# Second level of a block inverse moved from two to four quarters of the TensorE array

## The diff under test

At the second level heads 2 and 3 of a group keep the diagonal quarters, while heads 0 and 1 go through the two off-diagonal ones: their products come out in the other 64 partitions, so the turned inverse is needed there too. VectorE's two turns of 32 rows become one of 128 rows, and two ScalarE copies bring the turned blocks of heads 0 and 1 across. Results go to two PSUM banks instead of one, and the heads are taken in the order 0, 2, 1, 3, at the third level too.

```diff
+        def products1(k, e):
+            return slot4(k)[e][:, 0:64]
+        def updates1(k, e):
+            return slot4(k)[e][:, 64:128]
+        def pairs1(k, at):
+            return span4(k, 0, 2).rearrange("p (e c) -> p e c", e=2)[:, :, at:at + 64]
+        def across(k):
+            return [(m, m // 2, m % 2) for m in (0, 2, 1, 3)]
...
             def lower(k, lv):
...
-                for m, h, r, p in heads(k) if lv == 1 else ():
-                    for out_, rows, right in quarters(lv):
-                        last = pe.matmul(products(k, lv, out_)[right, w * m:w * m + w], ssm[rows, lv, m, right], inverse_of(k, lv)[rows, m, :], start=True, stop=True)
+                for m, e, p in across(k) if lv == 1 else ():
+                    for b, rows in enumerate(HALVES):
+                        put = rows if e else HALVES[1 - b]
+                        last = pe.matmul(products1(k, e)[put, w * p:w * p + w], ssm[rows, lv, m, rows], inverse_of(k, lv)[rows, m, :], start=True, stop=True)
...
             def update(k, lv):
...
                 if lv:
                     pe.wait_ge(ttw_set[lv - 1], k + 1)
+                    pe.wait_ge(ttu_set[lv - 1], k + 1)
...
-                for m, h, r, p in heads(k) if lv == 1 else ():
-                    turned = ttw[:, k % 2, m, :]
-                    for out_, rows, right in quarters(lv):
-                        last = pe.matmul(updates(k, lv, out_)[right, w * m:w * m + w], turned[right, right], xs[right, k % 2, w * m:w * m + w], start=True, stop=True)
+                for m, e, p in across(k) if lv == 1 else ():
+                    for b, rows in enumerate(HALVES):
+                        src, turned = (rows, ttw[rows, k % 2, m, :]) if e else (HALVES[1 - b], ttu[HALVES[1 - b], k % 2, 0, p, :])
+                        last = pe.matmul(updates1(k, e)[rows, w * p:w * p + w], turned, xs[src, k % 2, w * m:w * m + w], start=True, stop=True)
...
+            def copy_across(k):
+                act.wait_ge(ttw_set[0], k + 1)
+                if k >= 2:
+                    act.wait_ge(u_mm[1], k - 1)
+                for b, rows in enumerate(HALVES):
+                    last = act.copy(ttu[HALVES[1 - b], k % 2, 0, :, 32:64], ttw[rows, k % 2, 0:2, 32:64])
+                last.then_inc(ttu_set[0], 1)
...
                     keep_lower(k, 0)
+                    copy_across(k)
                     keep_lower(k, 1)
...
                 if lv == 0:
-                    dve.transpose(ttw[at[1], y, :, at[1]], xc1[at[1], y, :, :])
-                    dve.transpose(ttw[at[3], y, :, at[3]], xc1[at[3], y, :, :]).then_inc(ttw_set[0], 1)
+                    dve.transpose(ttw[:, y, :, own[1]], xc1[:, y, :, :]).then_inc(ttw_set[0], 1)
```

More of the change, by code:

```diff
@@ L192, in layer_kernel @@
         xt0 = sb("xt0", [P, 2, 4, 2, 64], scope=sL)
-        above_xt0 = sb("above_xt0", [P, 2 * H0 * P - 2 * 4 * 2 * 64 - 2 * 2 * 64], scope=sL)
-        ttu = sb("ttu", [P, 2, 2, 64], scope=sL)
+        above_xt0 = sb("above_xt0", [P, 2 * H0 * P - 2 * 4 * 2 * 64], scope=sL)
         rt_ = sb("rt_src", [P, 2, 8, P], scope=sL)
@@ L209, in layer_kernel @@
         tw = sb("tw", [P, 2, 4, P], scope=sT)
-        ttw = sb("ttw", [P, 2, 4, P], scope=sT)
+        ttw = sb("ttw", [P, 2, 4, 64], scope=sT)
+        ttu = sb("ttu", [P, 2, 2, 2, 64], scope=sT)
         ah = sb("ah", [P, 2, 4, P + DK], scope=sT)
@@ L466, in layer_kernel @@
         sqs_set = sem("sqs_set")
-        ttu_set = sem("ttu_set")
+        ttu_set = [sem(f"ttu_set{n}") for n in range(2)]
         ttw_set = [sem(f"ttw_set{n}") for n in range(LEVELS - 1)]
@@ L842, in chunk_pool @@
             pool.memset(ttw[:, :, :, :], 0.0).then_inc(zero_set, 1)
+            pool.memset(ttu[:, :, :, :, :], 0.0).then_inc(zero_set, 1)
             bs = Count(pool, bx_set)
@@ L952, in chunk_pe @@
             pe.wait_ge(lm_set, MASKS)
-            pe.wait_ge(zero_set, 5)
+            pe.wait_ge(zero_set, 6)
             def cols(bk, m, w=P):
@@ L1005, in lower @@
                         last = pe.matmul(products0(k, half_), ssm0[rows, :], inverse_of(k, 0)[rows, :, :].rearrange("p h c -> p (h c)"), start=True, stop=True)
-                for m, h, r, p in heads(k) if lv == 2 else ():
-                    last = pe.matmul(joined(k)[HALVES[m % 2], w * p:w * p + w], ssm[HALVES[0], lv, m, HALVES[1]], inverse_of(k, lv)[HALVES[0], m, :], start=True, stop=True)
-                for m, h, r, p in heads(k) if lv == 1 else ():
-                    for out_, rows, right in quarters(lv):
-                        last = pe.matmul(products(k, lv, out_)[right, w * m:w * m + w], ssm[rows, lv, m, right], inverse_of(k, lv)[rows, m, :], start=True, stop=True)
+                for m, e, p in across(k) if lv == 2 else ():
+                    last = pe.matmul(joined(k)[HALVES[e], w * p:w * p + w], ssm[HALVES[0], lv, m, HALVES[1]], inverse_of(k, lv)[HALVES[0], m, :], start=True, stop=True)
+                for m, e, p in across(k) if lv == 1 else ():
+                    for b, rows in enumerate(HALVES):
+                        put = rows if e else HALVES[1 - b]
+                        last = pe.matmul(products1(k, e)[put, w * p:w * p + w], ssm[rows, lv, m, rows], inverse_of(k, lv)[rows, m, :], start=True, stop=True)
                 last.then_inc(x_mm[lv], 1)
@@ L1020, in update @@
                         last = pe.matmul(updates0(k)[rows, :], xt0[:, k // 4 % 2, k % 4, half_, :], xs0[:, k % 2, 1 - half_, :], start=True, stop=True)
[L1021 to L1025, removed]
-                for m, h, r, p in heads(k) if lv == 1 else ():
-                    turned = ttw[:, k % 2, m, :]
-                    for out_, rows, right in quarters(lv):
-                        last = pe.matmul(updates(k, lv, out_)[right, w * m:w * m + w], turned[right, right], xs[right, k % 2, w * m:w * m + w], start=True, stop=True)
+                for m, e, p in across(k) if lv == 2 else ():
+                    turned = ttw[HALVES[1], k % 2, m, :] if e else ttu[HALVES[0], k % 2, 1, p, :]
+                    last = pe.matmul(closed(k, e)[:, w * p:w * p + w], turned, xs[HALVES[e], k % 2, w * p:w * p + w], start=True, stop=True)
+                for m, e, p in across(k) if lv == 1 else ():
+                    for b, rows in enumerate(HALVES):
+                        src, turned = (rows, ttw[rows, k % 2, m, :]) if e else (HALVES[1 - b], ttu[HALVES[1 - b], k % 2, 0, p, :])
+                        last = pe.matmul(updates1(k, e)[rows, w * p:w * p + w], turned, xs[src, k % 2, w * m:w * m + w], start=True, stop=True)
                 last.then_inc(u_mm[lv], 1)
@@ L1193, in keep_lower @@
                 if lv == 1:
-                    last = act.copy(xs[:, k % 2, 0:4 * (SUB << lv)], products(k, lv, 0))
+                    last = act.copy(xs[:, k % 2, 0:4 * (SUB << lv)].rearrange("p (e c) -> p e c", e=2), pairs1(k, 0))
                 if lv == 2:
@@ L1202, in copy_turned @@
                     act.wait_ge(u_mm[LEVELS - 1], k - 1)
-                act.copy(ttu[HALVES[0], k % 2, :, :], ttw[HALVES[1], k % 2, 0:4:2, HALVES[1]]).then_inc(ttu_set, 1)
+                act.copy(ttu[HALVES[0], k % 2, 1, :, :], ttw[HALVES[1], k % 2, 0:2, :]).then_inc(ttu_set[1], 1)
             def keep_factors(k):
@@ L1381, in keep_update @@
                 if lv == 1:
-                    last = dve.scalar_tensor_tensor(out=inverse_of(k, 2)[:, :, 0:w], in0=inverse_of(k, 1), scalar=halves[:, lv, 0:1],
-                                                    in1=updates(k, lv, 0).rearrange("p (h t) -> p h t", t=w), op0=ALU.mult, op1=ALU.subtract)
+                    last = dve.scalar_tensor_tensor(out=inverse_of(k, 2)[:, :, 0:w].rearrange("p (e q) t -> p e q t", e=2), in0=inverse_of(k, 1).rearrange("p (e q) t -> p e q t", e=2),
+                                                    scalar=halves[:, lv, 0:1], in1=pairs1(k, 64).rearrange("p e (q t) -> p e q t", t=w), op0=ALU.mult, op1=ALU.subtract)
                 if lv == 2:
-                    last = dve.tensor_scalar(tw[HALVES[1], k % 2, :, 0:w].rearrange("p (q e) t -> p e q t", e=2),
+                    last = dve.tensor_scalar(tw[HALVES[1], k % 2, :, 0:w].rearrange("p (e q) t -> p e q t", e=2),
                                              span4(k, 0, 2)[HALVES[1], :].rearrange("p (e c) -> p e c", e=2)[:, :, 0:128].rearrange("p e (q t) -> p e q t", t=w),
@@ L1395, in turn_inverse @@
                 at = [slice(2 * SUB * b, 2 * SUB * b + 2 * SUB) for b in range(4)]
+                own = at[0:2]
                 if lv == 0:
-                    dve.transpose(ttw[at[1], y, :, at[1]], xc1[at[1], y, :, :])
-                    dve.transpose(ttw[at[3], y, :, at[3]], xc1[at[3], y, :, :]).then_inc(ttw_set[0], 1)
-                else:
-                    dve.transpose(ttw[at[2], y, :, at[2]], xc1[at[2], y, :, :])
-                    dve.transpose(ttw[at[2], y, :, at[3]], xc2[at[3], y, :, 0:2 * SUB]).then_inc(ttw_set[1], 1)
```

(4 more changed lines are left out.)

## The computation

```python
def step(carry, x):
    S_f, S_s = carry
    S_f = fdt * S_f; S_s = sdt * S_s
    err_f = vt - einsum('bhk,bhkv->bhv', kt, S_f)
    err_s = vt - einsum('bhk,bhkv->bhv', kt, S_s)
    S_f = S_f + bt * kt[..., :, None] * err_f[..., None, :]
    S_s = S_s + bt * kt[..., :, None] * err_s[..., None, :]
    S_fc = cap(S_f + rf * S_s); S_sc = cap(S_s + rf * S_f)
    return (S_fc, S_sc), fg * (qt @ S_fc) + sg * (qt @ S_sc)
```

## The kernel as it stood

| | |
|---|---|
| median of 3 runs | 3078.35 us (3069.62 to 3081.05) |
| profiled execution | 3071.01 us, its span 3069.2 us |
| TensorE busy, whole span | 86% |
| VectorE / ScalarE / GpSimd busy | 75% / 52% / 45% |
| window 1500 to 1700 us, inside the loop | TensorE 196.97 us, VectorE 162.97, ScalarE 88.80, GpSimd 134.91; granted TensorE clock 1.00 |
| one turn of the loop (start of line 1029 to its next start: 1499.77, 1510.90) | 11.13 us |

### Its profile

One profiled execution on the slowest core, in us unless ns is written; L12 is line 12 of the kernel. 1 busy time (PEld: TensorE's weight loads), 2 busy tenths in 40 slices (PEclk: granted clock), 3 DMA queues, 4 the chain that ended last, 5 costly groups with the idle time before them and its releaser, 6 DMA issues. The chain is left out here.

```text
span 3069.2 us, 68844 instructions
## 1 busy us (share of the span) xinstructions
PE 2648.2 (86%) x24613; PEld 1773.4 (58%) x24613; DVE 2313.0 (75%) x4183; ACT 1602.5 (52%) x4014; POOL 1367.1 (45%) x2167
## 2 busy tenths in 40 slices
PE   0889996749999999999999999999573988888888
PEld 0654443637777777777777777777472932222223
DVE  8868887956868688786878878765786477877775
ACT  0459996853434444444444444444582645555555
POOL 1113233115756667676666757666555024211111
PEclk9989997978999999999999999999797979999999
DMA  2016656862242333224233322321684212111110
GB/s 63 1 69 241 242 246 250 251 193 45 41 89 67 61 70 81 55 61 88 67 61 70 81 53 63 81 67 49 239 275 141 76 32 39 25 28 25 22 22 28
DMA packets 459979, 288.37 MB, mean 94 GB/s; under 512 B 375251, under 2 KB 419859, under 8 KB 450835
## 3 DMA queue, kind: packets, MB, share of 16 engines
q1 hardware_dynamic: 450422, 254.56, 30.4%
q10 hardware_dynamic: 4608, 16.78, 1.8%
q0 software_dynamic: 4608, 12.59, 1.2%
HBM read 153.83 MB, written 129.99 MB: 92 GB/s over the span
## 5 line engine op out<-in xcount | busy, mean ns | idle before, releaser
L2535 DVE TENSOR_REDUCE mx<-banks 128x2 f32<-128x1024 f32 (+3 forms) x384 | 358.2, 956 | 106.7 <-PE banks L1979 84.3
L2240 ACT ACTIVATE probs<-banks 128x1024 f32<-128x1024 f32 (+3 forms) x384 | 307.1, 811 | 245.9 <-PE banks L2001 238.9
L1765 POOL TENSOR_SCALAR_AFFINE_SELECT probs<-probs 128x256 f32<-128x256 f32 x256 | 103.7, 407 | 524.9 <-ACT probs L2240 524.7
L874 POOL TENSOR_SCALAR xc<-xc,halves 128x64 f32<-128x64 f32 (+1 forms) x256 | 150.6, 588 | 268.4 <-DVE xc L1379 255.5
L1858 PE MATMUL banks<-wproj,xnT 128*128 128x512 f32 x512 | 264.7, 599 | 0.6 <-DVEq L497 0.6
L1180 ACT COPY ssm<-banks 16x64 f32<-16x64 f32 (+2 forms) x896 | 216.7, 242 | 50.1 <-PE banks L977 37.9
L1227 ACT COPY ah<-banks 128x768 f32<-128x768 f32 x128 | 102.3, 799 | 254.5 <-PE banks L1050 254.5
L1050 PE MATMUL banks<-stk,tw 128*128 128x192 f32 x1024 | 204.7, 344 | 0.5 <-DVE tw L1385 0.5
L2001 PE MATMUL banks<-q_less,k_parts 64*128 64x512 bf16 (+3 forms) x768 | 133.6, 345 | 80.9 <-DVE mx L2535 59.9
L2018 PE MATMUL banks<-probs,vaug 128*9 128x256 f32 (+3 forms) x1920 | 196.1, 450 | 0.0
L1218 ACT ACTIVATE nycv<-banks 128x512 f32<-128x512 f32 x128 | 76.5, 598 | 207.4 <-PE banks L1040 207.4
(11 more groups left out here) (368 smaller groups left out, 6762.2 us busy)
## 6 DMA issues: line engine op xcount, KB each, us to landing
proj_s<-prj SPq DMA_DIRECT2D x32, 2048.0 KB, 6.8
qkv_t<-proj_s SPq DMA_DIRECT2D x32, 1536.0 KB
ka<-proj_s ACTq DMA_DIRECT2D x32, 512.0 KB, 4.9
mem_s<-o_sb SPq DMA_DIRECT2D x32, 512.0 KB, 2.7
om<-mem_s SPq DMA_DIRECT2D x32, 512.0 KB, 4.0
om<-proj_s SPq DMA_DIRECT2D x32, 512.0 KB, 4.9
nblk_s<-ssa POOLq DMA_DIRECT2D x32, 256.0 KB, 4.4
blk_s<-res SPq DMA_DIRECT2D x16, 512.0 KB, 4.2
```

The costliest lines, as they stand in the source:

```text
L874: pool.tensor_scalar(inverse_of(k, lv + 1)[:, :, w:2 * w], inverse_of(k, lv), halves[:, lv, 1:2], None, ALU.mult).then_inc(half_set, 1)
L2240: act.activation(probs[:, s % 2, :, at:at + w], slot_of((kind, s, k))[:, :, 0:w], ACT.Exp, scale=D1 ** -0.5).then_inc(b_read, 1)
L2535: dve.tensor_reduce(mx[:, s % 2, c, :, t:t + 1].rearrange("p e a -> p (e a)"), slot_of((kind, s, k))[:, :, 0:w], AX, ALU.max).then_inc(a_r ...
```

## On the chip

The kernel now needs 1.7% less time.

The changed kernel takes 3025.18 us (median of 4 runs, 3019.68 to 3032.93) against 3078.19 us before (4 runs): 53 us less between the medians. The ratio is 0.9834 by the means of the runs, 95% interval 0.9805 to 0.9864. The profiled execution has a span of 3017.9 us, before 3069.2.

What follows compares the result with a forecast made beforehand. The prediction took TensorE to bound the chunk loop: 0.22 us less for each of two blocks, 0.44 us x 128 turns = 56 us at most, taken as 52 us. It forecast 3026 us, range 3010 to 3060.

Steps and rivals of the forecast that it cites:

- Independent quarters: Second level's products and update: each array quarter takes one instruction per 55 ns by itself; four save 0.22 us per block.
- The rival: Second-level blocks: all quarters share one instruction per 27 ns; nothing saved, 0.1 us a turn lost, 3091 us; no separate chance.
- Both blocks on the path: Around the second level TensorE's blocks follow without idle time, so products and update together save 0.44 us a turn.
- The additions: Two small ScalarE copies, about 0.5 us, fit 2.05 us of idle time, ending by 1509.95, before the products' end near 1510.1.
- The turns that keep a part: Chunk-loop turns where VectorE is late with the inverse's rows save less: 52 us taken instead of 56 us.
- The sum: Whole chunk loop: 0.44 us a turn over 128 turns, 56 us saved at most.

## Afterwards

### Why the prediction was right

**The main cause.** The chunk loop is bound by TensorE (busy for 1410 of 1436 us before, 1355 of 1387 after). In the second level's blocks a 64 x 64 quarter of the array took one float32 instruction per about 55 ns, with two quarters in use as with four. The old second level kept two quarters busy and left two idle. With the quarters alone taken back, and the added copies, the second bank and VectorE's merged turn kept, the kernel took 3074.72 us, a ratio of 1.0007 (0.9994 to 1.0021) to before, and both blocks went from 0.43 back to 0.66 us: the use of four quarters is the gain, all of it within that interval.

**Independent quarters.** The prediction took from the third level, whose two quarters share their rows, and from the second, whose two don't, that each quarter runs by itself, and expected 0.22 us less for each of the two blocks. The trace has 0.22 us less for the products and 0.21 for the update, from a block's start to the next block's. Sixteen weight loads went from 0.54 to 0.32 us; less the 0.135 us of one load, that is a mean of 27 ns from one start to the next with two quarters and 12 ns with four. The single starts come in rounds of as many loads as quarters are in use, about 7 ns apart, and the next round starts 55 to 58 ns after the last, with two quarters and with four alike. The rival, a common limit of 27 ns for all quarters, is excluded by that. The Trainium skill says in "TensorEngine Tiling (Array Packing)", section "Key Properties", that different tiles can load weights and multiply in parallel. This trace agrees, with 12 ns against 27.

**Both blocks on the path.** The prediction read this from TensorE's blocks that follow each other without idle time. With the update alone put back into two quarters, a turn took 10.92 us, against 11.13 with both in two quarters and 10.71 with both in four, and the kernel 3047.45 us.

**The additions.** The two small copies that ScalarE does to bring turned blocks into the other 64 partitions were sized at 0.5 us, within ScalarE's 2.05 us of idle time. They take 0.50 us, and the kernel that has them without the four quarters is no slower than before. Their margin came out smaller than forecast: the prediction had them end 0.15 us ahead of the products' end, and in an ordinary turn it was 0.06 us (1505.34 against 1505.40). Where VectorE is late, they end after it and hold up ScalarE's copy of the products.

**The turns that keep a part.** The sum was 0.44 us x 128 = 56 us, of which 52 us was kept, since VectorE would be late in some turns. The median turn gave 0.43 us and the loop 47.7 us, or 0.37 a turn, so the deduction was right in kind and too small in the profiled run: 127 x 0.43 = 55 us less 47.7 leaves 7 us, not 4. In one turn of 16, where VectorE begins another part of the small inverses, the turn takes 11.41 us against 11.46 before: the products wait 0.26 us for VectorE's first-level subtraction, and the update and the third level start late too, the one for ScalarE's copy behind the added ones, the other for VectorE. In another one of 16 it is 11.31 against 11.39. These two kinds, six turns of each in the loop, make up 4.4 of the 7 us; the rest is spread over other turns. VectorE's total wait for the update, over the stretch of 850 to 2200 us or so, fell from 59.7 to 8.7 us: its slack was just enough in the ordinary turns.

**How near the number came.** The forecast was 3026 us and the measured median 3025.18, nearer than the working warrants, and part of that is luck. The median before rests on four runs that lie 11 us apart. Against 13 further runs of the kernel before (median 3072.66 us) the difference is 47 us, about what the loop gave, and the spans of the two profiled executions differ by 51 us.

**What the prediction had no need of.** It didn't ask whether the order 0, 2, 1, 3 mattered. With the heads in the order 0, 1, 2, 3 the kernel took 3026.75 us and a median turn 10.76 us instead of 10.71: in the time no difference shows.

### What to carry to other kernels

- Where TensorE is the bottleneck, count the instructions of each quarter of the array, not their sum. Here 16 small float32 matmul instructions over two quarters took 0.59 us to the next block, and over four 0.37; blocks with quarters filled unequally were not measured. Independent work can be moved to idle quarters if the copy across partitions fits into an engine's idle time.
- Measure what a block costs from its start to the start of the next block, and check the consumers' idle time: here 0.54 us of VectorE's idle time before its subtraction paid for the 0.43 us, and about 0.1 us of it is left (0.07 in the turn shown), so that a further cut of these two blocks would gain little (an estimate from these numbers; no run tried it). The turns in which VectorE had no slack gave 0.05 to 0.08 us.

### What the hardware showed beyond that

- Matmuls of different quarters don't start in program order here. With all of heads 0 and 1 ahead of heads 2 and 3 in the source, the latter's first pair started 0.05 us before the former's second pair (1503.59 and 1503.64). The Trainium skill says otherwise in "TensorE: Matmul & The Clock Gate", Part 3, "The mechanism": that matmuls start and end strictly in the order of the program. By the recorded starts of this run they don't; their ends are modelled in the trace, so it shows nothing on those.
- A transpose of 128 x 128 by VectorE took 0.31 us, as long as one of 32 x 128 (0.30 us): four times the rows cost 0.01 us, so one instruction that also turns rows nobody needs took half the time of two.
- Between two TensorE blocks of different shape, the first start lies well behind the last start before it. The 16 products begin at 1504.97, their last at about 1505.18 (0.43 us less the 0.22 us of one, the mean of its group being 224 ns), and the state products start at 1505.34, some 0.15 us on, while the rounds inside a block start 58 ns apart. In the kernel before it is the same 0.15 us (0.59 less 0.44). No run took that gap apart, so what makes it stays open.
